# Two of eight chunk products of a state-space scan computed on GpSimd in halves, begun on marks from VectorE

**Profiler page.** How to read it: one execution, slowest core, us unless ns; L and a number is a source line. 1 busy time by engine, 2 the same in 40 slices (tenths; PEclk the granted TensorE clock), 3 DMA queues, 4 the chain that set the end, 5 groups by cost and what they waited for, 6 DMA issues and landing times.

```text
span 2635.4 us, 34766 instructions
## 1 busy us (share of the span) xinstructions
PE 2331.3 (88%) x13210; PEld 1374.3 (52%) x13210; DVE 2403.1 (91%) x2155; ACT 1649.4 (63%) x2758; POOL 122.0 (5%) x164
## 2 busy tenths in 40 slices
PE   5789999999999999999999999999999999999775
PEld 3445555555555555555555555555555555555442
DVE  2999999999999999999999999999999999999931
ACT  2456666666766666676666676666666666666532
POOL 0000000000000000000000000000000000000000
PEclk9899999999999999999999999999999999999986
DMA  4323333232332332333323233332223333322200
GB/s 148 123 82 124 105 128 105 102 124 84 127 105 104 115 116 102 106 118 113 105 102 124 84 127 105 128 105 102 110 98 117 114 105 111 120 99 87 83 9 10
DMA packets 69113, 274.98 MB, mean 104 GB/s; under 512 B 8539, under 2 KB 30948, under 8 KB 65252
## 3 DMA queue, kind: packets, MB, share of 16 engines
q1 hardware_dynamic: 66900, 268.55, 28.8%
q0 software_dynamic: 2048, 4.23, 0.6%
HBM read 258.52 MB, written 14.23 MB: 103 GB/s over the span
## 4 chain that ended last, share of the span: by engine, by line
DVE 49%; PE 33%; issue 9%; ACT 8%; DMA 0%; SPq 0%; DVEq 0%; POOLq 0%; POOL 0%; ACTq 0%
DVE hst L962 20%; PE yp L572 13%; PE fe L572 12%; PE ap L572 8%; DVE hst L974 8%; DVE hst L947 7%; DVE negm L996 5%; DVE cen L829 3%; ACT dec L462 2%; ACT pT L489 2%; DVE dtu L829 2%; ACT sq L395 1%; DVE x L829 1%; ACT sq L388 1%; ACT dtu L441 1%
## 5 line engine op out<-in xcount | busy, mean ns | idle before, releaser
L962 DVE TENSOR_TENSOR_SCAN hst<-dec,hst 128x1544 f32<-128x1544 f32 x256 | 858.8, 3365 | 0.0
L572 PE MATMUL yp<-hst,ident_s 128*128 128x386 f32 x2048 | 759.0, 515 | 11.5 <-DVE hst L974 11.5
L462 ACT ACTIVATE dec<-dt,a_neg 128x384 f32<-128x384 f32 x1024 | 541.6, 604 | 92.8 <-DVE hst L962 88.7
L572 PEld LDWEIGHTS yp<-hst,ident_s 128*128 128x128 f32 x2048 | 390.2, 198 | 301.6 <-issue 75.2
L974 DVE TENSOR_TENSOR hst<-hst,bc_rep 128x1544 f32<-128x1544 f32 x256 | 449.8, 1757 | 0.0
L947 DVE TENSOR_TENSOR hst<-dtu,bc_rep 128x1544 f32<-128x1544 f32 x256 | 443.9, 1755 | 2.2 <-PE yp L572 1.5
L489 ACT ACTIVATE pT<-ap 128x1544 f32<-128x1544 f32 (+1 forms) x128 | 186.2, 1455 | 317.5 <-PE ap L572 316.8
L996 DVE TENSOR_REDUCE negm<-ap 128x8 f32<-128x1544 f32 (+1 forms) x128 | 224.0, 1750 | 17.7 <-PE ap L572 17.7
L572 PE MATMUL fe<-x,tap_s 128*128 128x386 f32 x512 | 174.9, 495 | 7.3 <-DVE x L829 7.3
L572 PE MATMUL ap<-kT,qT 32*128 32x193 f32 (+1 forms) x2048 | 125.2, 361 | 56.6 <-ACT rden L505 48.9
L572 PEld LDWEIGHTS fe<-x_t,tokw_s 112*128 112x128 f32 x1344 | 161.1, 196 | 17.8 <-issue 9.1
(11 more groups left out here) (146 smaller groups left out, 2846.3 us busy)
## 6 DMA issues: line engine op xcount, KB each, us to landing
bc_rep<-bc_scratch SPq DMA_DIRECT2D x256, 772.0 KB, 5.2
x_t<-in_xh SPq DMA_DIRECT2D x32, 1176.0 KB, 9.2
h_scratch<-h_new SPq DMA_DIRECT2D x32, 193.0 KB, 5.7
h_res<-h_scratch SPq DMA_DIRECT2D x32, 193.0 KB, 2.6
out<-outb SPq DMA_DIRECT2D x32, 193.0 KB, 6.0
wsel<-in_wexp POOLq DMA_DIRECT2D x64, 64.5 KB, 2.1
h_new<-in_txt SPq DMA_DIRECT2D x32, 128.0 KB, 2.5
bc_scratch<-xd SPq DMA_DIRECT2D x32, 48.2 KB, 1.6
```

The source lines that it names most:

```text
L462: last = A(dec[:, slot, j, :, 1:T], src, ACT.Exp, scale=a_neg[:, k:k + 1])
L572: return pe.matmul(out_ps, lhsT, rhs, start=first, stop=last)
L962: V.tensor_tensor_scan(x, dec[:, slot, :, :, :].rearrange("p j b t -> p (j b t)"), x, 0.0, ALU.mult, ALU.add).then_inc(s["scan_done"], 1)
```

**Starting point.**

| what | before |
|---|---|
| time, median of 3 | 2639.42 us (2634.63 to 2639.96) |
| profiled execution, its own time | 2637.26 us |
| its span in the trace | 2635.4 us |
| VectorE busy | 2403.1 us (91%) |
| TensorE (matmuls) busy | 2331.3 us (88%) |
| ScalarE busy | 1649.4 us (63%) |
| GpSimd busy | 122.0 us (5%) |
| chain that ended last | VectorE 49%, TensorE 33%, no named wait 9%, ScalarE 8% |

**Task.**

```python
def step(h, t):
    dt_t, B_t, C_t, u_t = t
    h = jnp.exp(dt_t[:, :, None] * A) * h + (dt_t * u_t)[:, :, None] * B_t[:, None, :]
    return (h, jnp.einsum('bdn,bn->bd', h, C_t))          # 256 channels d, 16 states n
...
y = ys.transpose(1, 0, 2) + u * Dp
...
s = jnp.einsum('bhqd,bhkd->bhqk', q, k) * (1.0 / float(np.sqrt(HEAD_DIM)))
o = jnp.einsum('bhqk,bhkd->bhqd', jax.nn.softmax(s, axis=-1), v)
```

**Patch.** Chunks 5 and 7 take their product dtu x B on GpSimd, each in two pieces of 128 x 772; the other six stay on VectorE. In front of each attention maximum, once its scores are there, VectorE sets one element of `mark_s` and counts up the semaphore `window`. The four pieces (5a, 5b, 7a, 7b) of a pair wait for one mark each: those of the four maxima of the pair before. The scans of chunks 5 and 7 wait for both pieces of theirs, and ScalarE's square, which overwrites `dtu`, waits for both engines' products. `ORDER` is a new list, turned by most of an iteration and rearranged within it; cut here to the parts around the maxima and GpSimd's steps.

```diff
--- before.py
+++ after.py
@@ -56,8 +56,9 @@
 EPS = 1e-5
 SMALL = 1 / 64
 SLOTS = 4
-ON_DVE = (0, 1, 2, 3, 4, 5, 6, 7)
+ON_DVE = (0, 1, 2, 3, 4, 6)
 ON_POOL = tuple(c for c in range(NCH) if c not in ON_DVE)
+HALF = NG // 2
 LN_2, LN_3 = -0.49997422, 0.32797226
 ROOT = LN_3 ** 0.5
 SHIFT = LN_2 / (2 * ROOT)
@@ -73,27 +74,28 @@
 
 
 ORDER = (
-...
-    ("E f2", 3), ("A max00", 2), ("C dec 5", 1), ("C scan 4", 1), ("A s01", 2), ("E3 sq", 3), ("C sum 2", 1),
-    ("A max01", 2), ("C dec 6", 1), ("E3 var", 3), ("C drv 6", 1), ("A mt0", 2), ("E3 rstd", 3), ("F xp", 0),
-    ("A qaug0", 2), ("E3 nrm", 3), ("A st00", 2), ("C hc 4", 1), ("F xd", 0), ("C sum 3", 1), ("A pr00", 2),
-    ("E hh", 3), ("C scan 5", 1), ("A st01", 2), ("F dt", 0), ("A pr01", 2), ("F sp_v", 0), ("C scan 6", 1),
-    ("A pv0", 2), ("F sp_e", 0), ("E4 mean", 3), ("E4 sq", 3), ("A o_ev0", 2), ("E4 var", 3), ("F poly0", 0),
-    ("C hc 5", 1), ("A sel0", 2), ("E4 rstd", 3), ("F sp_q", 0), ("E4 xm", 3), ("C drv 7", 1), ("A rd0", 2),
-    ("A s10", 2), ("F sp_l", 0), ("C sum 4", 1), ("E msum", 3), ("A max10", 2), ("C dec 7", 1), ("F poly1", 0),
-    ("E lg", 3), ("A s11", 2), ("E top", 3), ("C sum 5", 1), ("A max11", 2), ("E lge", 3), ("E gate", 3),
-    ("F dtl", 0), ("A qaug1", 2), ("E gbc", 3), ("F dts", 0), ("C hc 6", 1), ("A pr10", 2), ("E gbias", 3),
-...
+...
+    ("K x", 2), ("C bc 2", 3), ("K txt", 1), ("C bc 3", 3), ("E out", 6), ("E store", 6), ("F bcst", 2),
+    ("F bc 0", 2), ("E hres", 4), ("C drv 7a", 3), ("A o0", 4), ("C drv 7b", 3), ("E wsel", 5), ("F hstore", 1),
+...
+    ("C sum 1", 2), ("E ga", 4), ("C hc 2", 2), ("E f1b", 4), ("A max00", 3), ("E gb", 4), ("C drv 5a", 2),
+    ("A s01", 3), ("C hc 3", 2), ("C dec 4", 2), ("E f2", 4), ("C drv 4", 2), ("A max01", 3), ("C drv 5b", 2),
+    ("E3 sq", 4), ("C dec 5", 2), ("E3 var", 4), ("C sum 2", 2), ("C scan 4", 2), ("E3 rstd", 4), ("A mt0", 3),
+    ("F xp", 1), ("A qaug0", 3), ("C dec 6", 2), ("E3 nrm", 4), ("C drv 6", 2), ("A st00", 3), ("C sum 3", 2),
+    ("A pr00", 3), ("E hh", 4), ("C scan 5", 2), ("F xd", 1), ("A st01", 3), ("F dt", 1), ("A pr01", 3),
+    ("F sp_v", 1), ("C hc 4", 2), ("A pv0", 3), ("F sp_e", 1), ("C scan 6", 2), ("E4 mean", 4), ("A o_ev0", 3),
+    ("C dec 7", 2), ("A sel0", 3), ("C sum 4", 2), ("E4 sq", 4), ("F poly0", 1), ("C hc 5", 2), ("F sp_q", 1),
+    ("E4 var", 4), ("A rd0", 3), ("A s10", 3), ("F poly1", 1), ("F sp_l", 1), ("C sum 5", 2), ("C hc 6", 2),
+    ("E4 rstd", 4), ("A max10", 3), ("E4 xm", 4), ("A s11", 3), ("E msum", 4), ("A max11", 3), ("E lg", 4),
+    ("C sum 6", 2), ("E top", 4), ("F dtl", 1), ("A mt1", 3), ("E lge", 4), ("E gate", 4), ("A qaug1", 3),
+    ("E gbm", 4), ("A st10", 3), ("C scan 7", 2), ("K mm0", 0), ("A pr10", 3), ("K mm1", 0), ("A st11", 3),
+...
 )
 LAG = {"K": -1, "F": 0, "C": 1, "A": 2, "B": 3, "E": 3}
 LAGS = tuple(lag for _, lag in ORDER)
@@ -141,6 +143,7 @@
         unit_s = sb("unit_s", [128, 1])
         ln_unit = sb("ln_unit", [128, 1])
         shift_s = sb("shift_s", [128, 1])
+        mark_s = sb("mark_s", [1, 1])
         a_neg = sb("a_neg", [128, H2 * NS])
         bias_c = sb("bias_c", [128, 3])
         bo_c, b2_c, e3_c = (bias_c[:, i:i + 1] for i in range(3))
@@ -221,7 +224,7 @@
             "x_in", "txt_in", "tok_mm", "tok_done", "h_out",
             "diag_done", "row_mm", "tap_done", "in_mm", "z_mm", "zs_done", "u_done",
             "xp_mm", "xd_evac", "bc_out", "b_in0", "b_in1", "c_in0", "c_in1", "dt_mm", "sp_step", "lp_step", "sq_step", "dt_done", "dtu_done",
-            "dec_done", "drv_done", "drive_done", "scan_done", "hc_done", "skip_mm", "y_mm", "g_done",
+            "dec_done", "drv_done", "drive_done", "window", "scan_done", "hc_done", "skip_mm", "y_mm", "g_done",
             "h1_scaled", "qk_mm", "qk_done", "v_mm", "v_done", "s_mm", "max_done", "mt_mm", "qaug_done",
             "st_mm", "p_done", "pv_mm", "oev_done", "sel_mm", "rd_ln", "rd_done", "o0_done", "o1_done", "ao_mm",
             "f1_mm", "gelu_done", "f2_mm", "hres_in", "hh_done", "msum_done", "lg_mm", "lg_done",
@@ -326,16 +329,18 @@
 
         @block.gpsimd
         def _(pool):
-            def drive(c):
-
-                half, g = c % H2, c // H2
+            def drive(c, part):
+
+                half, g, j0, k = c % H2, c // H2, HALF * part, 2 * ON_POOL.index(c) + part
 
                 def f(m, par):
                     pool.wait_ge(s[f"b_in{g % 2}"], 16 * (CH // 2 * m + g // 2 + 1))
                     pool.wait_ge(s["dtu_done"], m + 1)
                     need(pool, "y_mm", NCH * m + c - SLOTS + 1)
-                    pool.tensor_tensor(hst[:, c % SLOTS, :, :], dtu[:, par, half:half + 1, :].to_broadcast([128, NG, W]),
-                                       bc_rep[:, g % 2, 0, :, :], ALU.mult).then_inc(s["drv_done"], 1)
+                    need(pool, "window", 4 * (m - 1) + k + 1)
+                    pool.tensor_tensor(hst[:, c % SLOTS, j0:j0 + HALF, :],
+                                       dtu[:, par, half:half + 1, :].to_broadcast([128, HALF, W]),
+                                       bc_rep[:, g % 2, 0, j0:j0 + HALF, :], ALU.mult).then_inc(s["drv_done"], 1)
                 return f
 
             def o_first(a, _):
@@ -362,7 +367,7 @@
 
             pool.wait_ge(s["consts_in"], ALL_CONSTS)
             pool.wait_ge(s["preset_done"], PRESETS)
-            program({f"C drv {c}": drive(c) for c in ON_POOL}
+            program({f"C drv {c}{'ab'[p]}": drive(c, p) for c in ON_POOL for p in range(2)}
                     | {"A o0": o_first, "E wsel": select, "E out": final})
 
 
@@ -437,7 +442,8 @@
 
             def sp_square(f, par):
                 act.wait_ge(s["lp_step"], 3 * f + 1)
-                need(act, "drive_done", NCH * (f - 1))
+                need(act, "drive_done", len(ON_DVE) * (f - 1))
+                need(act, "drv_done", 2 * len(ON_POOL) * (f - 1))
                 A(dtu[:, par, :, :], sp_c[:, :, :], ACT.Square, bias=shift_s[:, :], scale=ROOT).then_inc(s["sq_step"], 1)
 
             def sp_log(f, _):
@@ -957,7 +963,7 @@
                     if c in ON_DVE:
                         V.wait_ge(s["drive_done"], len(ON_DVE) * m + ON_DVE.index(c) + 1)
                     else:
-                        V.wait_ge(s["drv_done"], len(ON_POOL) * m + ON_POOL.index(c) + 1)
+                        V.wait_ge(s["drv_done"], 2 * (len(ON_POOL) * m + ON_POOL.index(c) + 1))
                     x = hst[:, c % SLOTS, :, :].rearrange(flat)
                     V.tensor_tensor_scan(x, dec[:, slot, :, :, :].rearrange("p j b t -> p (j b t)"), x, 0.0, ALU.mult,
                                          ALU.add).then_inc(s["scan_done"], 1)
@@ -993,6 +999,7 @@
 
                 def f(a, _):
                     V.wait_ge(s["s_mm"], 4 * a + 2 * b + t + 1)
+                    V.memset(mark_s[:, :], 0.0).then_inc(s["window"], 1)
                     V.tensor_reduce(negm[0:n, t, :, :, HD].rearrange("p e g -> p g e"),
                                     ap[0:n, :, 0:W].rearrange("p g (e k) -> p g e k", e=GRP),
                                     AX.X, ALU.max, negate=True).then_inc(s["max_done"], 1)
```

**Forecast.** VectorE (74.64 us busy per 76.10 us period) was taken to bound, TensorE (69.62 us) close behind. Saving 1.6 us a period, 51 us over 32 pairs, less 4 us at the ends, gave 2592 us, range 2545 to 2655.

**Effect.** Change in run time: -3.6%.

The changed kernel takes 2540.51 us (2535.72 to 2545.74, six runs) against 2636.99 us, a ratio of 0.9639 with a 95% interval of 0.9621 to 0.9656: 96 us less. The forecast was 2592 us with a range from 2545 us, so the direction was right and the size too small by half.

What follows compares the result with a forecast made beforehand.

Steps and rivals of the forecast that it cites:

- the saving per period: Steady part, per pair: period falls from 76.10 to about 74.5 us, 1.6 us less, 51 us over 32 pairs.
- VectorE busy for 71.6 us: VectorE in one period: busy time falls from 74.64 to about 71.6 us, while TensorE's 69.62 us stays unchanged.
- 3.5 us of products: VectorE, per pair: two of eight products at 1.755 us each leave it, saving 3.5 us.
- 0.3 to 0.6 us of marks: VectorE, in front of the maxima: four tiny instructions at 0.07 to 0.2 us each give back 0.3 to 0.6 us.
- simply yield: GpSimd beside VectorE's products: GpSimd yields, not VectorE, whose overlapped product took 1.76 us, as undisturbed ones do.
- Pieces: GpSimd's 772-element half products: estimated 2.0 to 2.8 us each, against a maximum of 1.75 us.
- the feared spill: Each GpSimd piece runs over its maximum into the next VectorE instruction by 0.3 to 1.1 us.
- The strongest way to slower: Four 1.1 us spills plus chunk 7's scan waiting 0.5 us: 4.9 against 3.1 us, 2697 us; slower by over 0.2%: 0.18.
- The ends of the pipeline: Start and end of the kernel: the new order stretches the pipeline a little, costing 4 us.

**Why the prediction was wrong in size.**

**Main cause.** The kernel went from 2636.99 to 2540.51 us. Of the 99.9 us between the two profiled executions, 45.4 us are shorter periods at TensorE's full clock (76.10 to 74.48 us), 39.7 us are falls of that clock which no longer happen, and most of the rest are a shorter end. Both the moved products and the new order are needed: with the new order and all products on VectorE the kernel took 2639.56 us; with the products on GpSimd in the old order it took 2867.98 us, and 2634.91 us once a load was issued ahead of a store. Together they took 2540.51 us.

**The term that failed: the saving per period.** The forecast took a stretch of 76.10 us at the full clock as "about one period", expected 74.5 us after, and multiplied 1.6 us by 32. The 74.5 us came out (74.48 us on average). The period of before was the wrong base: only some periods were 76.1 us, others 77.8 or 79.4 us, with the same work in them, 77.52 us on average. The average saving was 3.0 us, not 1.6 us.

**What made the long periods.** In them TensorE's granted clock fell from 2.4 to 1.2 GHz, for 106 us in all between 200 and 2300 us, in the stretch where TensorE waits 0.7 us for a square and 1.2 to 1.8 us for a logarithm on ScalarE. In the 79.4 us periods VectorE waited 1.6 us for the layer norm in front of the expert layer (0.4 us else) and 1.7 us for the logits, in the 77.8 us ones only for the logits. Three extra matmuls a pair in these waits of the unchanged kernel took it from 2637.11 to 2598.95 us, with 10 us at 1.2 GHz left: the falls cost about 38 us (21 to 47 us by the interval of the ratio), and the 39.7 us counted from the periods agree. The page TensorE: Matmul & The Clock Gate of the Trainium skill (section "What's actually happening") states the same two clocks and says that how busy the engine has been recently decides between them. The run with filled waits agrees: 10 us at 1.2 GHz against 106. What in the changed kernel keeps the clock up isn't settled: between 200 and 2300 us the new order alone had 89 us at 1.2 GHz, the changed kernel 14 us, and the products alone in the old order, with the load ahead of the store, 27 us in the one execution profiled.

**That 74.5 us came out is luck.** The forecast had VectorE busy for 71.6 us in it, which leaves 2.9 us idle. The trace has 72.37 us busy and 2.09 us idle (before: 74.64 and 1.46 us): the work was put 0.8 us too low and the waiting 0.8 us too high. The waiting rose because VectorE's wait for TensorE's last sum of a pair went from 0.73 to 1.20 us and a wait of 0.49 us for the attention came new, while the 0.37 us for the layer norm went.

**What VectorE gained and gave back.** The forecast had 3.5 us of products less 0.3 to 0.6 us of marks, 3.1 us net; the trace has 2.27 us net. Two products hold VectorE for 3.34 us, as each starts a little ahead of its predecessor's end (kernel before, timeline):

```profile
1004.68 3.42 DVE L947 TENSOR_TENSOR hst<-dtu,bc_rep 128x1544 f32<-128x1544 f32 x2
1008.02 1.76 DVE L974 TENSOR_TENSOR hst<-hst,bc_rep 128x1544 f32<-128x1544 f32 x1
```

The marks cost nothing visible: each is a 0.06 us record inside the time of its maximum. GpSimd does not simply yield, as the forecast had it: its last sum stretches a VectorE product from 1.75 to 2.58 us, and a piece stretches another by 0.15 us, 0.97 us a pair in all. The forecast had read one meeting of the two engines, in which VectorE's product had started first, and took it for all.

**Pieces.** Estimated at 2.0 to 2.8 us, they take 1.68 us where a maximum covers them, so the feared spill of up to 1.1 us was 0.15 us. One of the four, with a scan behind its maximum, takes 6.26 us, and VectorE waits for it almost nowhere. The estimate scaled a 386-element instruction of 1.00 to 1.35 us, as if none of it were fixed; 772 elements cost only 0.68 us more than 386. The page GPSIMD Engine Reference of the Trainium skill (section "Elementwise — side-by-side cycle accounting") gives about 2.6 cycles for an element of a two-input elementwise instruction, at 1.2 GHz an estimate of 1.67 us for 772. The 1.68 us of the trace agree; for 386 elements the same estimate is 0.84 us and the trace has 1.00 us.

**The strongest way to slower** was four spills that hold VectorE up and a late scan of chunk 7. The hold-up is real: without GpSimd's waits for the marks a VectorE product took 3.24 us and the kernel 2560.91 us. With the marks the scans waited 2.3 us for GpSimd in the whole execution.

**The ends of the pipeline** were to cost 4 us. No run shows that cost: the start got 0.9 us shorter and the last three periods and the drain 13.9 us; 6.9 us of these came with the new order alone.

**What the forecast did not see: the products bring nothing without the order.** It treated the new list as a small cost at the ends. In the old list the two products stood in front of two maxima; with them moved to GpSimd in that list VectorE came to these maxima before TensorE had the scores ready, and waited 1.05 and 1.03 us there.

**What to carry to other kernels.**

Take the length of a period from many periods, and look at the granted clock of each: the difference between the average and the best is time that a change may free, or that a few matmuls without use in TensorE's waits may (38 us here). Work moved off a tight engine is gained only if what it hid is hidden again; here the move and the new order brought 96 us together and nothing each, the move even 231 us more until a load was issued ahead of a store. When an engine's program gets a new wait, follow every queue behind it: a wait on GpSimd held a store on SyncE, and the store a load, for 233 us.

**What the hardware showed beyond that.**

- Who is held up depends on the meeting. GpSimd's sum that starts 0.04 us ahead of a VectorE product takes its normal 1.00 us and the product 0.83 us more. A piece that starts in a scan waits through all of VectorE's two-input instructions behind it and ends in the next maximum, 13.23 us when GpSimd doesn't wait for the marks. The page SBUF — State Buffer of the Trainium skill (section "Who interferes with whom") has this as a lock that the first to issue keeps for the whole instruction, and a reduction as never part of it. The sum's row and the 1.68 us pieces in the maxima agree; the 13.23 us add that the waiting piece did not get in between VectorE's instructions either.
- One case does not fit that rule: the second half of chunk 5 starts 1.41 us ahead of a scan, yet the scan takes its normal 3.36 us and the piece 6.26 us, in 30 of the 32 pairs. It ends 1.49 us behind the scan's end, so most of its work seems to lie there. With the products on GpSimd in the old order and the load ahead of the store, the first half of chunk 5 starts 1.43 us ahead of a scan too, and there the piece takes 1.68 us and the scan 3.48 us. Why the two differ stays open.
